# A hybrid layer on eight cores: FFN norms of chunks 0 and 1 in mamba's steps, eight gate and up blocks beside the last scans, x loaded ahead of the weights

## The diff under test

- VectorE norms the FFN's chunks 0 and 1 inside mamba's chunks k = 2 and k = 3, with the code that norms mamba's own chunks (statistics at step 2, norm from step 4 on). The x tiles come from `xs1`, and the transposed tiles go to mamba's `xnt`, which the FFN now uses as `fxnt`.
- In the 8 steps of k = 3 TensorE runs the gate and up blocks 0 to 7 of FFN chunk 0, ScalarE their silu, VectorE their product.
- The weights of these blocks are loaded in the tail of k = 2, those of blocks 8 to 15 in the tail of k = 3; GpSimd converts all gate and up weights first (two a step), then the down weights.
- At the start x is loaded ahead of the weights on two queues; the statistics of the first two tiles begin before the constants are waited for, ScalarE copies the first transposed tiles, and the first z pair goes ahead of the projection to dt and B.
- `hsb`, `wd` and attention's buffers move to other SBUF addresses; `hsb` becomes 24 tiles.

```diff
@@ sync: load x and the first gate and up weights
+        for tt in range(2, 4):
+            e.dma_start(xt[tt][:], x_ext[tt * P:(tt + 1) * P, :]).then_inc(d_x[tt], 16)
...
         for k in range(NKM):
...
+            for tt in range(4):
+                if k == 0:
+                    e.wait_ge(m_xn, 4 + tt + 1)
+                else:
+                    e.wait_ge(d_mst[tt], 16 * k)
+                t = 4 * ((k + 2) % 4) + tt
+                src = x_ext if k < 2 else xs1
+                e.dma_start(xt[tt][:], src[t * P:(t + 1) * P, :]).then_inc(d_x[tt], 16)
...
-            if k == NKM - 1:
+            if k == 2:
                 e.wait_ge(m_xcmm, NPAIR)
                 e.wait_ge(d_wgc, 16 * NH)
                 for hi in range(8):
                     load_gate_up(0, hi)
+            elif k == 3:
                 e.wait_ge(m_zmm, NPAIR)
                 for hi in range(8, 16):
                     load_gate_up(0, hi)
@@ tensor
+        z_pair(0)
         x_proj(0)
         for k in range(NKM):
             for p in range(8):
                 n = 8 * k + p
                 dt_b(n, 0)
-                z_pair(n)
+                if n == 0:
+                    xc_pair(8)
+                else:
+                    z_pair(n)
                 dt_b(n, 1)
                 if k + 1 < NKM:
-                    xc_pair(n + 8)
+                    if n:
+                        xc_pair(n + 8)
                     if p >= 1:
                         conv(n + 7)
+                else:
+                    gate_up(0, 0, p)
...
-            if k + 2 < NKM:
-                m_transpose(k + 2, 0)
-                m_transpose(k + 2, 1)
+            m_transpose(k + 2, 0)
+            m_transpose(k + 2, 1)
...
-        f_transpose(0, 0, 0)
-        f_transpose(0, 0, 1)
         ffn(0)
@@ scalar
+        def gate_out(f, c, hi):
+            q = (f * NKF + c) * NH + hi
+            e.wait_ge(f_umm, q + 1)
+            if q >= 2:
+                e.wait_ge(f_h, q - 1)
+            e.activation(gs[hi % 2][:], psb[2 * (hi % 2)], AF.Silu, scale=1.0 / 127.0
+                         ).then_inc(f_silu, 1)
...
             decay(n)
-            if k + 2 < NKM and p == 3:
+            if p == 3:
                 m_sqrt(k + 2)
-            if k + 1 < NKM:
+            if k + 1 == NKM:
+                gate_out(0, 0, p)
+            else:
                 xc_out(n + 8)
@@ vector
+        def hidden(f, c, hi):
+            e.wait_ge(f_silu, (f * NKF + c) * NH + hi + 1)
+            e.tensor_mul(hsb[hi][:], gs[hi % 2][:], psb[2 * (hi % 2) + 1]).then_inc(f_h, 1)
...
+                if p == 2:
+                    m_stats(k + 2, 0)
+                    e.drain()
+                    m_stats(k + 2, 1)
+                elif p == 4:
+                    m_rstd(k + 2, 0, 4)
+                    m_norm(k + 2, 0)
+                    m_norm(k + 2, 1)
                 scan(n)
...
+                if k + 1 == NKM:
+                    hidden(0, 0, p)
...
-        for gi in range(2):
-            f_stats(0, 0, gi)
-            f_norm(0, 0, gi)
-            f_evac(0, 0, gi)
         ffn(0)
@@ gpsimd
-            if n < NH:
-                e.dma_start(wgu_c[n * P:(n + 1) * P, :], wgu_i[n * P:(n + 1) * P, :]
-                            ).then_inc(d_wgc, 16)
-                e.dma_start(wd_c[n * P:(n + 1) * P, :], wd_i[n * P:(n + 1) * P, :]
-                            ).then_inc(d_wdc, 16)
+            for hi in range(2 * n, min(2 * n + 2, 2 * NH)):
+                if hi < NH:
+                    e.dma_start(wgu_c[hi * P:(hi + 1) * P, :], wgu_i[hi * P:(hi + 1) * P, :]
+                                ).then_inc(d_wgc, 16)
+                else:
+                    lo = (hi - NH) * P
+                    e.dma_start(wd_c[lo:lo + P, :], wd_i[lo:lo + P, :]).then_inc(d_wdc, 16)
```

More of the change, by code:

```diff
@@ L128, in build_nc @@
     wgu = [sb(f"wgu{i}", F0 + i * 4096, 2048, BF16) for i in range(NH)]
[L129 to L134, removed]
+    fxnt = xnt
+    wd = [sb(f"wd{i}", F0 + 114688 + i * 2048, 1024, BF16) for i in range(NH)]
+    hsb = [sb(f"hsb{i}", F0 + (163840 if i < 8 else 168000) + i * 1024, 512, BF16)
+           for i in range(NH)]
+    gs = [sb(f"gs{i}", F0 + 172032 + i * 2048, 512, F32) for i in range(2)]
+    fxn = [sb(f"fxn{i}", F0 + 192576 + i * 2048, 1024, BF16) for i in range(2)]
+    xr = [sb(f"xr{i}", F0 + 196672 + i * 4096, 1024, F32) for i in range(3)]
     wt = [sb(f"wt{i}", F0 + i * 16384, 8192, BF16) for i in range(2)]
@@ L140, in build_nc @@
     kt = sb("kt", F0 + 65536, 16384, BF16)
[L141 to L147, removed]
+    vt = sb("vt", F0 + 114688, 16384, BF16)
+    probs = [sb(f"probs{i}", F0 + 147456 + i * 4096, 2048, BF16) for i in range(2)]
+    probt = [sb(f"probt{i}", F0 + 155648 + i * 4096, 2048, BF16) for i in range(2)]
+    ar = [sb("ar0", F0 + 106496, 1024, F32), sb("ar1", F0 + 110592, 1024, F32),
+          sb("ar2", F0 + 172032, 1024, F32)]
+    axn = [sb(f"axn{i}", F0 + 192576 + i * 2048, 1024, BF16) for i in range(2)]
+    cr = [sb(f"cr{i}", F0 + o, 1024, F32)
+          for i, o in enumerate((163840, 167936, 176192, 180288, 184384, 188480))] + ar
     ps_s = nc.alloc_psum_tensor("ps_s", [P, 4096], F32)
@@ L154, in S @@
         return nc.alloc_semaphore(name)
-    d_const, d_wx, d_wdb, d_wout = S("d_const"), S("d_wx"), S("d_wdb"), S("d_wout")
+    d_const, d_mask, d_wx, d_wdb, d_wout = (S("d_const"), S("d_mask"), S("d_wx"), S("d_wdb"),
+                                           S("d_wout"))
     d_win = [S(f"d_win{i}") for i in range(4)]
@@ L199, in build_nc, with normed_in, ln_of @@
     ptg = [sum((q + 8) // 8 for q in range(qi)) for qi in range(NT + 1)]
+    def normed_in(f, c):
+        return c in ((2, 3), (1, 2, 3))[f]
+    LN2 = 8
+    def ln_of(f, c, tt):
+        return (LN2 + c * 4 if f else (c - 2) * 4) + tt
     ring = []
     for f in range(2):
-        if f == 0:
-            ring += [(f, "ln", 0, tt) for tt in range(4)]
         for c in range(NKF):
-            if c + 1 < NKF:
+            if normed_in(f, c + 1):
                 ring += [(f, "ln", c + 1, tt) for tt in range(4)]
@@ L230, in stored @@
         return sorted(out.items())
-    X_LN = (1, 2, 3, 5)
-    X_RES = (4, 6, 7, 8)
+    X_LN = (1, 2, 3, 5, 7, 9)
+    X_RES = (4, 6, 8, 10)
     def sp_program(e):
@@ L254, in load_x @@
                 if pkind == "ln":
-                    e.wait_ge(f_xn, tile_of(pf, pc, ptt) + 1)
+                    e.wait_ge(f_xn, ln_of(pf, pc, ptt) + 1)
                 else:
@@ L288, in sp_program @@
             e.dma_start(win_stage[g % 4][:], w_in[g * P:(g + 1) * P, :]).then_inc(d_win[g % 4], 16)
+        e.dma_start(mask[:], mask_e[:]).then_inc(d_mask, 16)
         for k in range(NKM):
-            if k + 2 < NKM:
[L291 to L298, removed]
             for tt in range(4):
-                if k + 2 < NKM:
-                    e.wait_ge(m_xn, 4 * (k + 2) + tt + 1)
+                if k == 0:
+                    e.wait_ge(m_xn, 4 + tt + 1)
                 else:
                     e.wait_ge(d_mst[tt], 16 * k)
+                t = 4 * ((k + 2) % 4) + tt
+                src = x_ext if k < 2 else xs1
+                e.dma_start(xt[tt][:], src[t * P:(t + 1) * P, :]).then_inc(d_x[tt], 16)
+            for tt in range(4):
+                e.wait_ge(m_xn, 4 * (k + 2) + tt + 1)
                 t = 4 * k + tt
                 e.dma_start(xt[tt][:], x_ext[t * P:(t + 1) * P, :]).then_inc(d_x[tt], 16)
-            if k == NKM - 1:
+            if k == 2:
                 e.wait_ge(m_xcmm, NPAIR)
@@ L322, in sp_program @@
         e.wait_ge(m_g, NPAIR)
[L323 to L326, removed]
         for hi in range(16, NH):
             load_gate_up(0, hi)
-        load_x(0, "ln", 0, 3)
         e.wait_ge(d_wdc, 16 * NH)
@@ L332, in sp_program @@
             load_down(0, hi)
+        for tt in range(4):
+            e.wait_ge(d_mst[tt], 16 * NKM)
         for c in range(NKF - 1):
@@ L380, in m_transpose @@
             if n == 0:
-                e.wait_ge(d_const, 16 * 4)
+                e.wait_ge(d_const, 16 * 3)
             if n >= 2:
@@ L470, in out_proj @@
                     e.wait_ge(d_wout, 16 * 4)
-                if tt == 0:
-                    e.wait_ge(m_xcev, min(8 * k + 16, NPAIR))
+                if tt < 2 and k == NKM - 1:
+                    e.wait_ge(f_h, 7 + tt)
+                elif tt == 0:
+                    e.wait_ge(m_xcev, 8 * k + 16)
                 elif tt == 1:
-                    e.wait_ge(m_u, min(8 * k + 16, NPAIR))
+                    e.wait_ge(m_u, 8 * k + 16)
                 if tt >= 2:
@@ L488, in out_proj, with gate_up @@
                 i.then_inc(m_wo, 1)
+        def gate_up(f, c, hi):
+            q = (f * NKF + c) * NH + hi
+            if c == 0:
+                n = f * NH + hi
+                e.wait_ge(d_wgu[n % 8], 16 * (n // 8 + 1))
+            if f == 0 and c == 0:
+                if hi == 0:
+                    e.wait_ge(m_xnt, 20)
```

(166 more changed lines are left out.)

20 lines of the change are left out of this document (7 added, 13 removed).

## What the kernel has to compute

```python
# x: (8, 2048, 1024) float32
x = x + mamba(_layernorm(x), W_in, conv_w, W_x, W_dt, b_dt, W_Bp, D_param, W_out)
x = x + ffn(_layernorm(x), w_gate, w_up, w_down)
x = x + attn(_layernorm(x), W)
x = x + ffn(_layernorm(x), w_gate, w_up, w_down)

# mamba
xc, z = split(x @ W_in)                     # 2048 channels each
u = silu(causal_depthwise_conv4(xc))
dt_raw, B_raw = split(u @ W_x)              # 16 each
dt = clip(softplus(dt_raw @ W_dt + b_dt), 0.0001, 1.0)
ub = u * (B_raw @ W_Bp)
h[t] = h[t-1] * (1 - dt[t]) + ub[t]         # scan over positions
y = (h + D_param * u) * silu(z)
return y @ W_out

# ffn: integer weights, scaled by 1/127; 3072 hidden channels
h = silu(x @ wg.T) * (x @ wu.T)
return h @ wd.T
```

## Where the time went without the edit

| | |
|---|---|
| time, median of 3 runs | 2004.5 us (1979.66 to 2036.32) |
| profiled execution, its own time | 1990.7 us |
| its span, on the slowest core | 1989.2 us |
| TensorE busy | 1818.1 us, 91% of the span |
| VectorE busy | 690.9 us, 35% |
| ScalarE busy | 474.3 us, 24% |
| product of gate and up on VectorE (line 1038) | mean 687 ns |
| 0 to 32 us (start) | TensorE busy 4.00 us, granted clock 1.00 |
| 101 to 214 us (mamba, steps of chunk 0) | 107.41 us, clock 0.83 |
| 393 to 492 us (steps of chunk 2) | 90.92 us, clock 0.98 |
| 524 to 602 us (steps of chunk 3) | 54.42 us, clock 0.80 |
| 640 to 690 us (start of the FFN) | 27.33 us, clock 0.71 |
| 730 to 820 us (FFN) | 90.00 us, clock 1.00 |

### Profiler output for the unedited kernel

The page is one execution under the profiler, slowest core; times in us unless marked ns, Lnnn a source line. Parts: engine busy times, 40 slices in busy tenths (PEclk is TensorE's granted clock), DMA queues, the critical chain, the costliest instruction groups (busy, mean ns, idle before and its releaser), DMA issues.

```text
span 1989.2 us, 22921 instructions; the slowest of 8 cores (1961.4 to 1989.2 us)
## 1 busy us (share of the span) xinstructions
PE 1818.1 (91%) x8600; PEld 819.9 (41%) x8600; DVE 690.9 (35%) x1057; ACT 474.3 (24%) x591; POOL 244.7 (12%) x235
## 2 busy tenths in 40 slices
PE   4999999999865699999999969988978999999999
PEld 2433434433322344444444434444534444444444
DVE  5264256365362331322312136344313123131111
ACT  1355156165260120211201101132212012021010
POOL 2645136154020000000000100000000000000000
PEclk9988889999978799999999979998989999999999
DMA  8875345444405701111110272333191020210101
GB/s 263 147 113 85 85 85 85 97 90 64 146 24 184 248 23 64 43 34 73 43 64 22 37 167 93 106 128 127 63 329 53 32 75 22 80 45 25 64 1 53
DMA packets 48523, 178.11 MB, mean 90 GB/s; under 512 B 6399, under 2 KB 6655, under 8 KB 46112
## 3 DMA queue, kind: packets, MB, share of 16 engines
q1 hardware_dynamic: 34560, 115.50, 17.8%
q0 software_dynamic: 5792, 31.79, 11.2%
q10 hardware_dynamic: 8064, 29.36, 3.9%
HBM read 174.87 MB, written 52.43 MB: 114 GB/s over the span
## 4 chain that ended last, share of the span: by engine, by line
PE 78%; DVE 7%; DMA 6%; issue 3%; ACT 3%; DVEq 2%; SPq 1%; POOL 0%; ACTq 0%; POOLq 0%
PE ps_s L562 32%; PE ps_s L585 15%; PE ps_s L395 8%; PE ps_s L483 6%; PE ps_s L434 5%; PE ps_s L695 3%; PE ps_s L624 3%; PE ps_s L612 3%; PE ps_s L653 3%; DMA wd<-wd_c 2%; DMA ar<-xs 2%; DVE bns L867 1%; DVE th L922 1%; DMA xr<-xs 1%; DVE ub L934 1%
## 5 line engine op out<-in xcount | busy, mean ns | idle before, releaser
L562 PE MATMUL ps_s<-fxnt,wgu 128*128 128x512 bf16 x3072 | 672.0, 381 | 18.6 <-DVE hsb L1038 15.3
L562 PEld LDWEIGHTS ps_s<-fxnt,wgu 128*128 128x128 bf16 x3072 | 301.0, 98 | 383.1 <-issue 27.7
L585 PE MATMUL ps_s<-wd,hsb 128*128 128x512 bf16 x1536 | 335.7, 381 | 0.0
L1038 DVE TENSOR_TENSOR hsb<-gs,ps_s 128x512 bf16<-128x512 f32 x192 | 131.8, 687 | 478.1 <-ACT gs L809 477.4
L809 ACT ACTIVATE gs<-ps_s 128x512 f32<-128x512 f32 x192 | 114.8, 598 | 751.1 <-PE ps_s L562 750.1
L395 PE MATMUL ps_s<-xnt,win 128*128 128x512 bf16 x1024 | 263.1, 416 | 2.4 <-ACT xcr L720 1.2
L585 PEld LDWEIGHTS ps_s<-wd,hsb 128*128 128x128 bf16 x1536 | 150.8, 98 | 183.0 <-issue 3.8
L395 PEld LDWEIGHTS ps_s<-xnt,win 128*128 128x128 bf16 x1024 | 102.4, 105 | 147.0 <-issue 78.5
L434 PE MATMUL ps_s<-xcr,diag 128*128 128x512 bf16 x512 | 125.8, 402 | 9.2 <-ACT u L729 9.2
L1022 DVE SCALAR_TENSOR_TENSOR xr<-ps_s,xr 128x512 f32<-128x512 f32 x64 | 41.2, 685 | 253.0 <-PE ps_s L585 253.0
L483 PE MATMUL ps_s<-wout,yb 128*128 128x512 bf16 x512 | 119.5, 397 | 4.8 <-POOL yb L1252 4.8
(11 more groups left out here) (97 smaller groups left out, 1163.7 us busy)
## 6 DMA issues: line engine op xcount, KB each, us to landing
xr<-xs SPq DMA_DIRECT2D x60, 512.0 KB, 3.9
wgu<-wgu_c SPq DMA_DIRECT2D x48, 512.0 KB, 11.3
xt<-x SPq DMA_DIRECT2D x24, 512.0 KB, 9.1
wgu_c<-wgu_i POOLq DMA_DIRECT2D x24, 512.0 KB, 7.0
wd<-wd_c SPq DMA_DIRECT2D x48, 256.0 KB, 6.7
ar<-xs SPq DMA_DIRECT2D x20, 512.0 KB, 5.0
win_stage<-w_in SPq DMA_DIRECT2D x8, 1024.0 KB, 13.7
xs<-xt SPq DMA_DIRECT2D x16, 512.0 KB, 2.6
```

Of the source, the lines that this page charges most:

```text
L562: i = e.matmul(psb[2 * (hi % 2) + gu], wgu[hi][:, col:col + P], fxnt[c % 2][:, dj * 512:(dj + 1) * 512], start=(dj == 0), stop=(dj == ND - 1))
L585: i = e.matmul(psb[4 + 2 * (tt % 2) + half], hsb[:, hi * 512 + tt * P:hi * 512 + (tt + 1) * P], wd[hi][:, half * 512:(half + 1) * 512], st ...
L1038: e.tensor_mul(hsb[:, hi * 512:(hi + 1) * 512], gs[hi % 2][:], psb[2 * (hi % 2) + 1]).then_inc(f_h, 1)
```

## Forecast, written ahead of the run

The prediction took TensorE to bound the kernel almost everywhere, but not between mamba and the FFN. Its terms summed to 62 - 18 + 10 = 54 us off 2004.5, about 1950 us; it took 1948, range 1918 to 1978.

## On the chip

The edit saved 3.5% of the run time.

The changed kernel takes 1919.67 us (median of 4 runs) where the kernel before takes 1992.08 us in the same comparison (median of 4). The ratio is 0.9654 with a 95% interval of 0.954 to 0.9769: faster. Taken so, the changed kernel needs 1918.9 us (1917.27 to 1919.81), and the kernel before, as timed together with the experiments, 1983.4 us (1980.16 to 1986.45). That is 64.5 us more.

A forecast was written before the change was run, and what follows sets the result against it.

The forecast's parts named there:

- The 35 us gap closes to about 1 us: Between mamba's last output projection and the FFN's first gate and up matmul: 35 us nearly without TensorE work shrink to about 1.
- Eight blocks of 3.5 us are 28 us less behind mamba: Eight of FFN chunk 0's 24 gate and up blocks fit TensorE's room in mamba's last eight steps: 28 us less.
- The blocks' products cost 6 us on VectorE's chain: In mamba's last eight steps: one more product of 0.69 us each on VectorE's chain, about 6 us in all.
- Two norms and their tails cost 12 us: In two mamba chunks: statistics half hidden, norms and copies some 4 us each, transposes in the tails some 2 us each.
- The start brings 10 us, by a first projection that comes 10 us earlier: At the kernel's start: x loaded in front lets the first projection, waiting until 31.9 us, begin about 10 us earlier.
- The sum of 54 us from 2004.5 us: Whole kernel: 62 us gained, 18 given back, 10 from the start, so 54 off 2004.5, about 1950 us.
- Slower, if the denser work brought the clock of the FFN down to 0.83: FFN chunks behind the seam: clock from 1.00 to 0.83, some 350 us grow by 70, about 2020 us; slower: chance 0.04.

## Afterwards

### Why the prediction was right, and what it mis-sized

The main cause, stated outright: the wait between mamba and the FFN is gone, and a third of the first chunk's gate and up work has moved into time in which TensorE was idle. Before, TensorE stood nearly idle for 35 us while the last x tiles were stored, loaded again, normed and transposed. With the norms moved into mamba's steps, and of the rest of the change only the new order of the weights' loads, the kernel took 1958.3 us, 25.1 less than the 1983.4 of the kernel before on the same chip. The order of the loads was not what closed the gap: in the kernel before the weights of the first 16 blocks had landed 21 us before the output projection ended. With the eight blocks beside the last scans as well the kernel took 1931.7 us, 26.6 less again; with the new start on top 1918.9, 12.8 less.

- *The 35 us gap closes to about 1 us.* Right: from the last output projection to the first block the trace now shows no wait, where 34 to 35 us had been. No wait for weights took its place.
- *Eight blocks of 3.5 us are 28 us less behind mamba.* Right: with them put back behind mamba the kernel took 1946.5 us, 27.6 more, and the gate and up blocks of chunk 0 grew from 55.25 to 82.88 us. TensorE had the room: the step's length is set by VectorE and ScalarE.
- *The blocks' products cost 6 us on VectorE's chain.* Mis-sized: a step grew from 9.60 to 9.95 us, 2.8 us over the eight. The product is there with its 0.67 us, 0.60 of it in the chain, but VectorE's clip of dt behind it got faster, from 0.95 to 0.69 us, because it now starts after GpSimd's product, not during it (below): 0.60 - 0.26 = 0.34 us a step.
- *Two norms and their tails cost 12 us.* A little small: about 7 us in each of the two chunks, and with the norms moved mamba ended 14.8 us later. The statistics made one step 13.2 us long, the first norms another 10.9, and the tail waits for norm and transposes. Against this stands a gain of 3.9 us that the sum left out: chunk 0's gate and up blocks no longer start at the low clock behind the gap (2.1 us), and chunk 1's transposes no longer stand among them (1.8 us).
- *The start brings 10 us, by a first projection that comes 10 us earlier.* Right in size, and in part by luck. The first projection came only 5.6 us earlier (6.3 on the mean of the cores), since x itself arrives at 13.4 us and VectorE converts the first weights only behind the norms. With the old start put back the kernel took 12.8 us more, of which the traces show some 9 as the start's. About 3 of these arise between the first projection and the first output projection, for which the prediction had no term; their cause stays open.
- *The sum of 54 us from 2004.5 us.* The sum is 10 us short of the measured 64.5, a little in every part: the norms brought 25.1 us where the prediction had 34 - 12 = 22, the blocks 26.6 where it had 28 - 6 = 22, the start 12.8 where it had 10. The base was high too: it was the median of three executions from 1979.66 to 2036.32 us, where 1983 is the better figure. Both errors push the forecast the same way, up: 1950 lies 30 us above the measured time. The mechanism was right, but that the time still fell inside the range, less than 2 us above its lower end of 1918, is owed to the width of the range.
- *Slower, if the denser work brought the clock of the FFN down to 0.83.* It did not: the FFN chunks behind ran at a granted clock of 1.00, 678 to 930 us on all cores. The 0.83 itself was seen on two cores of one execution of the kernel before and not again: with the old start put back all cores showed 0.94 or 0.95 between 101 and 214 us. What brought it down there stays open. Those two cores reached their first output projection at 214.2 us, the other six between 203.7 and 209.7 us, and that is why the profiled executions stand further apart than the kernels do.

The clock at the seam was 0.55 in the 35 us gap before and is 1.00 in the same place after. The Trainium skill, "TensorE: Matmul & The Clock Gate", section "What's actually happening", says that an idle TensorE is taken to half rate and that activity releases it. The trace agrees. What it is worth here is a by-product of the closed gap, the 2.1 us by which the first blocks behind the gap were slow. That the last output projection takes 21.58 us, 23.44 before, comes from the blocks in the steps ahead of it: with the gap closed and the blocks put back behind mamba it still took 22.62 us, at a clock of 0.95.

### What to carry to other kernels

Where one stage hands over to the next through DRAM, look at the seam first: a store, a load, a norm and a transpose in a row cost 35 us here with TensorE all but idle, and the same code in the earlier stage's steps cost 7 us a chunk. Then look for stages in which the engine that bounds the kernel is idle because another chain sets the step; work of the next stage put there counts almost in full (26.6 to 27.6 us, of 27.6), as long as it adds little to that chain. And take the time before from more than three executions: a base that is 21 us too high moves the forecast by more than any term of this sum was wrong.

### What the runs showed that was not expected

GpSimd's product holds up VectorE's norm and clip. In the changed kernel's tail the norm of one tile takes 1.76 us while GpSimd's product runs, and 0.80 us right after it; the timeline shows

```profile
597.49 1.76 DVE L934 TENSOR_SCALAR xnb<-xt,frstd,fnmr 128x1024 bf16<-128x1024 f32 x1
...
599.78 0.80 DVE L934 TENSOR_SCALAR xnb<-xt,frstd,fnmr 128x1024 bf16<-128x1024 f32 x1
```

```profile
596.58 2.13 POOL L1296 TENSOR_TENSOR yb<-th,sz 128x1024 bf16<-128x1024 f32 x1 [1.41 <-DVE th L984]
```

and in the kernel with the norms alone, where the norm starts earlier in GpSimd's product, it takes 2.35 us:

```profile
602.87 2.12 POOL L1277 TENSOR_TENSOR yb<-th,sz 128x1024 bf16<-128x1024 f32 x1 [1.41 <-DVE th L962]
```

```profile
603.19 2.35 DVE L912 TENSOR_SCALAR xnb<-xt,frstd,fnmr 128x1024 bf16<-128x1024 f32 x1
```

Both norms end 0.54 to 0.55 us after GpSimd's product (599.25 against 598.71, 605.54 against 604.99), whenever they started. The clip of a step does the same. With the blocks behind mamba it starts inside GpSimd's product, ends 0.56 us after it and takes 0.95 us; in the changed kernel it starts after the product and takes 0.69. First the kernel with the blocks behind mamba, GpSimd's product and the clip, then the clip of the changed kernel:

```profile
564.15 2.12 POOL L1286 TENSOR_TENSOR yb<-th,sz 128x1024 bf16<-128x1024 f32 x1 [1.41 <-DVE th L976]
...
565.88 0.95 DVE L957 TENSOR_SCALAR th<-th 128x1024 f32<-128x1024 f32 x1
```

```profile
569.04 0.69 DVE L965 TENSOR_SCALAR th<-th 128x1024 f32<-128x1024 f32 x1
```

The Trainium skill, "SBUF — State Buffer", section "Who interferes with whom", says that VectorE in a two-port mode and GpSimd contend for a shared pair of ports, and that whichever issues first holds it for the whole instruction while the other is fully blocked. The rows agree that norm and clip wait for the product's end, though none shows in which mode VectorE ran. But 0.54 us behind that end is less than the 0.80 that the norm takes alone, so some of it had been done, or was hidden, by then.
